# Who issues the loads of the experts' weights: from SyncE's queue to ScalarE's

## The diff under test

The function `next_weights` moves from SyncE's program to ScalarE's. SyncE called it after the row loads of expert e, for expert e + 4. ScalarE calls it at the end of expert e - 1, after the high split, for expert e + 4; the first one is called ahead of the loop. Since the calls run one expert ahead, one set of loads more goes to buffer 0, and SyncE's last wait counts it. The wait for `hi_split` goes, as ScalarE makes that split itself; `start` is advanced before `after_expert` is called, so that it counts the pairs done.

```diff
@@ for_blocks
                         for h in range(2):
                             body(start + q, h, w, turn, q)
+                    start = start + counts[w]
                     if after_expert:
                         after_expert(w, turn, start)
-                    start = start + counts[w]
@@ block.sync
-            def next_weights(w, turn, start):
-
-
-                e = turn * NW + w
-                sp.wait_ge(hi_split, e + 1)
-                sp.wait_ge(lo_split, e + 1)
-                sp.wait_ge(down_lo_split, start + 1)
-                weights.load(sp, w, (e + NW) % E)
-
...
-            for_blocks(sp, body, after_expert=next_weights,
+            for_blocks(sp, body,
                        read_turn=lambda sp, turn: unpack(sp.snap(word_register, min_val=0, max_val=MAX_WORD)))
...
-                sp.wait_ge(weights.loaded[w], weights.LOADS * (E // NW + 1))
+                sp.wait_ge(weights.loaded[w], weights.LOADS * (E // NW + (2 if w == 0 else 1)))
@@ block.scalar
                 act.wait_ge(weights_used, turn * NW + w)
                 weights.split_hi(act, (w + AHEAD) % NW, turn + (w + AHEAD) // NW)
+                next_weights(turn * NW + w + 1, (w + 1) % NW, start)
+
+            def next_weights(e, w, pairs_done):
+
+                act.wait_ge(lo_split, e + 1)
+                act.wait_ge(down_lo_split, pairs_done + 1)
+                weights.load(act, w, (e + NW) % E)
...
             copy_rowsT(0)
 
+            act.wait_ge(lo_split, 1)
+            act.wait_ge(down_lo_split, 1)
+            weights.load(act, 0, NW)
             for_blocks(act, body, after_expert=split_ahead)
             results_out(count_pairs(act), 0)
```

## The computation

```python
T, D, F, E, TOP_K, C = 2048, 256, 176, 32, 6, 768
scores = softmax(x2d @ wg_router.T)              # (T, E)
topk_w, topk_idx = top_k(scores, TOP_K)          # weights normalised to sum 1
xe = rows of x2d queued by expert                # (E, C, D), at most C each
g = einsum('ecd,edf->ecf', xe, w_gate)
u = einsum('ecd,edf->ecf', xe, w_up)
ye = einsum('ecf,efd->ecd', silu(g) * u, w_down)
y = sum over the TOP_K results of a token, each times its weight
out = layernorm(x + y + shared_expert(x2d))
```

## Baseline

| | |
|---|---|
| time, median of 3 runs (lowest to highest) | 1173.88 us (1173.33 to 1178.87) |
| the profiled execution: time, span of the trace | 1174.61 us, 1172.9 us |
| busy over the span: PE, PEld, DVE, ACT, POOL | 86%, 79%, 63%, 52%, 55% |
| busy from 850 to 1120 us (270 us): PE, PEld, DVE, ACT, POOL | 243.69, 217.27, 212.92, 194.08, 206.54 us |
| granted TensorE clock from 850 to 1120 us | 0.98 of full speed |
| DMA in that stretch | 54% of the 16 engines, 156 GB/s |

### Profiler output for the unedited kernel

The page is one execution under the profiler, slowest core; times in us unless marked ns, Lnnn a source line. Parts: engine busy times, 40 slices in busy tenths (PEclk is TensorE's granted clock), DMA queues, the critical chain, the costliest instruction groups (busy, mean ns, idle before and its releaser), DMA issues. The chain is left out here.

```text
span 1172.9 us, 24980 instructions
## 1 busy us (share of the span) xinstructions
PE 1009.8 (86%) x7232; PEld 925.9 (79%) x7233; DVE 735.3 (63%) x1909; ACT 611.7 (52%) x1546; POOL 649.6 (55%) x874
## 2 busy tenths in 40 slices
PE   4899999999999999999999898854999999999700
PEld 3789999999999999999999776644888888888600
DVE  3443445557558557567476565542788888888668
ACT  3455545455545545554554522312777777777602
POOL 1233344444665565565565755440777777777853
PEclk9899999999999999999999989986999999999955
DMA  6765655656565332322222573312555555555484
GB/s 214 206 190 168 173 171 157 177 159 180 171 197 178 111 102 64 100 87 77 87 77 73 164 233 105 108 50 76 162 167 168 152 160 171 170 166 153 123 341 160
DMA packets 152852, 174.40 MB, mean 149 GB/s; under 512 B 14005, under 2 KB 138172, under 8 KB 152640
## 3 DMA queue, kind: packets, MB, share of 16 engines
q1 hardware_dynamic: 141920, 148.04, 42.3%
q0 software_dynamic: 10848, 25.30, 6.1%
HBM read 102.45 MB, written 77.37 MB: 153 GB/s over the span
## 5 line engine op out<-in xcount | busy, mean ns | idle before, releaser
L835 POOL TENSOR_TENSOR fr_probs<-fr_probs,fr_causal 128x256 f32<-128x256 f32 x128 | 99.7, 779 | 317.9 <-ACT fr_probs L774 317.9
L770 ACT ACTIVATE fr_capped<-fr_ps_s 128x256 f32<-128x256 f32 x128 | 49.3, 385 | 218.2 <-PE fr_ps_s L644 218.2
L1536 POOL DMA_INDIRECT results<-ex_out,ex_number x130 | 133.7, 1028 | 34.0 <-issue 34.0
L1120 DVE TENSOR_TENSOR fr_oT_lo<-fr_ps_oT,fr_oT_hi 128x256 fp32r<-128x256 f32 x128 | 54.1, 423 | 132.8 <-ACT fr_oT_hi L764 132.4
L827 POOL DMA_INDIRECT queues<-fr_rows,fr_place_i x96 | 99.4, 1035 | 42.5 <-DVE fr_rows L1056 24.1
L844 POOL TENSOR_TENSOR fr_wo_lo<-fr_wo_raw,fr_wo_hi 128x256 fp32r<-128x256 f32 x128 | 93.6, 731 | 11.7 <-ACT fr_wo_hi L779 11.7
L819 POOL TENSOR_TENSOR fr_pairs<-fr_vT,fr_cT 128x256 f32<-128x256 f32 x128 | 82.1, 642 | 24.8 <-PE fr_ps_y L626 23.1
L625 PE MATMUL fr_ps_y<-fr_pairs,fr_toeplitz 128*128 128x256 f32 x256 | 79.6, 392 | 9.0 <-DVE fr_weighted L1132 5.2
L53 PE MATMUL fr_ps_acc<-fr_wo_hi,fr_oT_hi 128*128 128x256 f32 x256 | 82.7, 323 | 3.5 <-DVE fr_oT_lo L1120 2.9
L53 PE MATMUL fr_ps_k<-fr_xT_hi,at_w_hi 128*128 128x256 f32 x256 | 82.9, 324 | 0.0
L887 DVE COPY fr_v<-fr_ps_qv 128x512 f32<-128x512 f32 x63 | 43.6, 692 | 62.1 <-PE fr_ps_qv L55 62.1
(11 more groups left out here) (263 smaller groups left out, 3460.8 us busy)
## 6 DMA issues: line engine op xcount, KB each, us to landing
queues<-filler SPq DMA_DIRECT2D x48, 516.0 KB, 5.2
ex_rows<-queues SPq DMA_DIRECT2D x65, 258.0 KB
fr_wo_raw<-in_L_attn_w_out_dram SPq DMA_DIRECT2D x128, 128.0 KB, 2.1
fr_toeplitz<-padded_kernels SPq DMA_DIRECT2D x32, 512.0 KB, 4.7
results<-zero_row SPq DMA_DIRECT2D x24, 512.0 KB, 4.4
co_res<-results SPq DMA_DIRECT2D x8, 1536.0 KB, 17.7
ew_gate_up<-in_L_ffn_w_gate_dram SPq DMA_DIRECT2D x36, 176.0 KB
ew_gate_up<-in_L_ffn_w_up_dram SPq DMA_DIRECT2D x36, 176.0 KB
```

The lines of the kernel that those rows point to most:

```text
L835: pool.tensor_tensor(half, half, causal[:].unsqueeze(1).broadcast_to([P, GB, N]), ALU.mult)\
L1536: pool.indirect_dma_start(results, bass.IndirectOffsetOnAxis(ap=number[h][:, a:a + 1], axis=0), out[h][a][:], None, bounds_check=results.s ...
```

## Timing with the edit

Run time went up by 1.6%.

| | before | after |
|---|---|---|
| time, median (lowest to highest), same chip | 1174.64 us (1173.33 to 1178.87) | 1193.76 us (1193.58 to 1193.95) |
| ratio, 95% interval | | 1.0156 (1.0130 to 1.0183) |
| span of the profiled execution | 1172.9 us | 1192.2 us |
| end of the first expert to end of the last | 819.18 to 1105.19: 286.0 us | 817.12 to 1124.65: 307.5 us |

The kernel became 19.1 us slower. The expert stage grew by 21.5 us; its first expert ends 2.1 us earlier (why, no run here was made to tell), and what follows the last takes 67.7 us before and 67.6 us after (span less the end of the last expert).

What follows compares the result with a forecast made beforehand. The prediction took TensorE, the busiest engine, to wait on a ring of short steps in the expert stage. It summed 1173.9 + 31 (later silu) - 8 (rows' wait) to about 1197 us, range 1170 to 1224.

Steps and rivals of the forecast that it cites:

- a ring of silu on ScalarE and product on VectorE: Expert stage: TensorE's work on a block waits on sums, silu, product, then TensorE's sums of the next block.
- 0.45 us of room: Start of an expert: the silu can be at most 0.45 us later before TensorE stalls.
- The issuing costs 2.45 us: Between split and silu: five DMA issues per expert with register work take 2.45 us, partly hidden by the 1.49 us split.
- 1.0 us for each of 31 experts: Expert stage: TensorE loses 1.0 us per expert, the middle of 0.5 and 1.6 us; about 31 us in all.
- 8 us come back from the rows' wait: Expert stage: weights no longer delay the rows' loads; 8 us gained, as new stalls take part of 16.1 us.
- The 16.1 us: TensorE and its weight loads idle on rows, counted as 6.0 + 10.1 us.
- The rival: Expert stage: issuing wholly hidden, all 16 us of rows' waits vanish, 1158 us; chance of faster by over 0.5%: 0.14.

## Review

### Why the time was foreseen and its place was not

**The main cause.** The kernel slowed by 19.1 us (ratio 1.0156) because ScalarE's sequencer (the part of the engine that reads its program and issues DMAs) now issues five DMAs for each expert between the split of weights and the next silu, and at the end of each turn of four experts the read of the plan (how many blocks each expert has) and the loop's return come behind them. With one of the five issues on ScalarE the kernel took the time of before (ratio 1.0002), with three 1.0042. With ScalarE issuing only at the ends of turns, a quarter of the calls, it took 1189.2 us against 1173.5 us. Seven experts that begin a turn carry 20.5 of the 21.5 us by which the expert stage grew: 12.7 us more idle time of TensorE, and 7.8 us more busy time, nearly all of it (7.7 us) in the five of them in which the clock fell: 10.2 us busy each, where the other two have 8.66.

**That TensorE waits on a ring of silu on ScalarE and product on VectorE, with 0.45 us of room at the start of an expert: right, but half of the ring was left out.** The silu came about 1.5 us later inside a turn, and TensorE stalled 0.92 us. The forecast looked at the silu alone. The kernel before already stalled up to 0.81 us once an expert for a product that came late behind VectorE's own steps, 1.8 us after its silu had ended.

**The issuing costs 2.45 us, of which the split hides a part: right, and so was its size inside a turn.** On ScalarE the five issues took 2.4 us, from 0.3 us after the split's start to 2.7 us. The forecast of a stall of 1.0 us for each expert met 0.92 us inside a turn.

**1.0 us for each of 31 experts, 31 us in all: this is the step that failed.** A stall was taken for a longer period. Inside a turn the periods grew only from 9.35 to 9.39 us, since the new stall took the place of old ones. Around 946 to 948 us the weight loads of the kernel before idled 0.55 us on rows and 0.26 us on a product, 0.81 us for one expert; in the kernel after they idle 0.92 us, once. As far as the timelines show, the old stalls went because the late silu gives rows and VectorE time to catch up; no run was made to isolate it. Where they stayed the stall did cost time: with ScalarE issuing everywhere but at the ends of turns (ratio 1.0084), the first expert after one without issues had both, 0.85 and 0.8 us, and took 10.03 us where it took 9.22 before. At the start of a turn the stall was 2.3 us and not 1.0 us, as the read of the plan and the return of the loop lost their cover: 1.5 us passed between last issue and silu, against 0.2 us inside a turn. With the plan read one block earlier the silu moved forward by 0.7 us and the seven periods fell from 11.75 to 10.40 us in the profiled executions, but the ratio only from 1.0156 to 1.0128: the read is a part, and most of the loss stays with the issuing and the loop's return. The 0.5 us of delay that still set the start of a turn apart after that were not split further.

**The fall of the clock was not in the sum.** At such a start the granted clock was still 1.00 in the first 0.5 us after TensorE's weight loads had idled 2.3 us, and then 0.50 for most of the next 3.5 us. By the Trainium skill, page "TensorE: Matmul & The Clock Gate", section "What's actually happening", a gate in front of the array passes all or half of the 2.4 GHz pulses, by how busy the array has been; the trace agrees in that 0.50 is what it shows from 853.2 to 854.0 and from 855.0 to 855.6 us, and 1.00 before and after.

**8 us come back from the rows' wait: wrong in two ways.** The 16.1 us were a sum of the matmuls' and the weight loads' idle time, which are two records of the same stalls; the weight loads alone show 10.1 us from 850 to 1120 us. And the wait was worth nothing by itself: with no weights loaded in the stage at all, it fell from 12.4 to 1.0 us and the time didn't move (ratio 1.0012, interval 0.9997 to 1.0027), as the wait on the product grew by 9.5 us. The wait on rows and the wait on VectorE's product stood in each other's place.

**The two misses offset each other, and that is luck.** Too much was counted inside the turns (24 us of growth, where 1.0 us came) and too little at their starts (7 us, where 20.5 us came, over a third of it by the clock); less the 8 us, 1197 us came out, and 1193.8 us was measured. The rival, in which all issuing hides and the rows' wait comes back as time, was wrong in both halves: one issue for each expert hid, five did not, and even with one the kernel was no faster (ratio 1.0002).

### What to carry to other kernels

An engine that computes can issue DMAs for nothing only as far as its queued work covers the time of its sequencer: here about 1.4 us, where one issue of five cost nothing and three cost 0.42%. Look for what already hides in that cover, above all at the end of an outer loop, where register reads and branches come behind the new issues. Don't book a wait as a gain before you have asked which wait ends second: here the rows' wait was worth nothing, as the wait on VectorE's product was right behind it. And when a product is late, look whether its input was late or the engine that makes it was busy with something else: here the silu had ended 1.8 us before its product began.

### What the runs showed of the hardware that was not expected

- In the changed kernel an issue on ScalarE mostly holds its sequencer for 0.40 to 0.43 us, two small ones for 0.81 us, 2.4 us for the five with the register work between. The Trainium skill, page "DMA: Bandwidth & Descriptors", section "Issuing engines are not separate DMA queues", says that issuing on several engines saves only the sequencer's time to start a DMA, "which is usually small relative to the DMA itself". No run here with a second queue was faster than the kernel before, which agrees with the first half. The trace differs on the size: 2.4 us of issuing stand beside 2.5 to 3.5 us from issue to landing.
- The sequencer runs well ahead of its engine: the first issue began 0.2 to 0.3 us after the first of four activations of the split, while all four took 1.5 us.
- A stall of about 2 us in a stage in which TensorE was 95% busy before the change (270.4 of 286.0 us) can be followed by a fall of the clock that costs another 1.5 us. It did so in five of seven cases, with 1.9 to 2.1 us of idle time in the period, and didn't in two, with 1.8 and 2.0 us. With the plan read earlier it still did so in two of seven, with 1.25 us of idle time, and didn't in five, with 1.2 to 1.6 us. The length of the stall alone doesn't tell them apart.
- Two of VectorE's steps, a subtraction over 48 x 256 and one over 128 x 256 elements, take 0.42 to 0.48 us where they don't overlap with GpSimd's split of weights. In the kernel before they took 1.6 to 2.2 us 30 times, each time beside that split, and the product behind them was late. In the kernel after, where the split begins in VectorE's idle time, none took over 0.73 us.
